# A fused window-attention and mixture block: another order for one exponential, one normalisation and one group of scores

**Trace summary.** How to read it: one execution, slowest core, us unless ns; L and a number is a source line. 1 busy time by engine, 2 the same in 40 slices (tenths; PEclk the granted TensorE clock), 3 DMA queues, 4 the chain that set the end, 5 groups by cost and what they waited for, 6 DMA issues and landing times.

```text
span 4983.3 us, 169500 instructions
## 1 busy us (share of the span) xinstructions
PE 4602.7 (92%) x65156; PEld 3544.4 (71%) x65156; DVE 3672.7 (74%) x9383; ACT 2997.9 (60%) x6016; POOL 2171.0 (44%) x2444
## 2 busy tenths in 40 slices
PE   6999999999999999999999999999999999999998
PEld 4777777777777777777777777777777777777776
DVE  7777777777777777777777777777777777777775
ACT  4666566656665666656655665566656665666564
POOL 2444444444444444444444444444444444444444
PEclk9999999999999999999999999999999999999999
DMA  1111111111111111111111111111111111111110
GB/s 45 31 28 25 26 31 27 26 26 31 27 27 26 31 27 27 25 31 27 27 25 31 27 27 25 31 26 27 25 31 26 27 25 31 26 27 25 28 29 14
DMA packets 233688, 137.70 MB, mean 28 GB/s; under 512 B 183515, under 2 KB 233563, under 8 KB 233660
## 3 DMA queue, kind: packets, MB, share of 16 engines
q1 hardware_dynamic: 230760, 135.70, 11.3%
q10 hardware_dynamic: 2900, 1.61, 0.1%
HBM read 40.85 MB, written 19.27 MB: 12 GB/s over the span
## 4 chain that ended last, share of the span: by engine, by line
PE 64%; DVE 25%; issue 9%; DVEq 1%; POOL 0%; ACT 0%; DMA 0%; SPq 0%; POOLq 0%
PE mm L378 19%; PE mm L488 12%; PE ps_s L420 9%; PE mm L405 6%; DVE rowsum L816 5%; PE mm L457 5%; PE mm L447 4%; PE mm L431 4%; DVE that L783 3%; DVE prob L799 3%; DVE prob L820 2%; PE mm L389 2%; DVE rowmax L806 2%; DVE rowinv L818 2%; DVE st L766 2%
## 5 line engine op out<-in xcount | busy, mean ns | idle before, releaser
L1027 POOL TENSOR_TENSOR biased<-yb,b2s 128x384 f32<-128x384 f32 x512 | 518.5, 1013 | 2190.9 <-ACT yb L633 2190.9
L488 PE MATMUL mm<-w2s,hT 128*64 128x96 f32 x21504 | 1204.8, 257 | 3.0 <-ACT yb L633 3.0
L488 PEld LDWEIGHTS mm<-w2s,hT 128*64 128x64 f32 x21504 | 1150.6, 145 | 12.7 <-issue 4.0
L691 ACT ACTIVATE hT<-mm,drop 128x392 f32<-128x392 f32 x1536 | 811.0, 587 | 298.1 <-PE mm L378 293.3
L799 DVE SCALAR_TENSOR_TENSOR prob<-ps_s,score_scale,bias 128x392 f32<-128x392 f32 (+1 forms) x1024 | 486.5, 517 | 314.8 <-PE ps_s L420 314.8
L633 ACT ACTIVATE yb<-mm 128x384 f32<-128x384 f32 x512 | 251.4, 491 | 697.2 <-PE mm L488 697.2
L420 PE MATMUL ps_s<-kd,q 128*64 128x196 f32 x6144 | 639.5, 337 | 5.0 <-DVE prob L799 5.0
L447 PEld LDWEIGHTS mm<-probT,vd 128*64 128x64 f32 x12288 | 403.9, 138 | 324.8 <-ACT probT L633 275.5
L447 PE MATMUL mm<-probT,vd 128*64 128x49 f32 x12288 | 464.6, 225 | 145.2 <-ACT probT L633 143.7
L1033 POOL TENSOR_TENSOR weighted<-biased,gate 128x384 f32<-128x384 f32 x512 | 521.9, 1019 | 48.5
L420 PEld LDWEIGHTS ps_s<-kd,q 128*64 128x64 f32 x6144 | 418.1, 135 | 168.2 <-DVE prob L799 87.7
(11 more groups left out here) (126 smaller groups left out, 8019.0 us busy)
## 6 DMA issues: line engine op xcount, KB each, us to landing
kd<-k SPq DMA_DIRECT2D x512, 147.0 KB, 2.9
x_in<-in_x SPq DMA_DIRECT2D x384, 42.0 KB
xr<-in_x SPq DMA_DIRECT2D x384, 42.0 KB
out<-acc SPq DMA_DIRECT2D x384, 42.0 KB
x_in<-in_x SPq DMA_DIRECT2D x128, 21.0 KB
xr<-in_x SPq DMA_DIRECT2D x128, 21.0 KB
out<-acc SPq DMA_DIRECT2D x128, 21.0 KB
w1s<-in_w ACTq DMA_DIRECT2D x1, 576.0 KB
```

The lines of the kernel that those rows point to most:

```text
L488: ins = nc.tensor.matmul(ps_h[SLOT * odd:SLOT * odd + SLOT, t * C:(t + 1) * C], hT[:, e * EC + j, at:at + SLOT], w2s[:, e * EC + j, :], st ...
L691: done(u, f"up{n}", nc.scalar.activation(hT[:, n, 0:T], ps[:, 0:T], ACT.Gelu, scale=drop[:, 1:2]))
L1027: nc.gpsimd.tensor_tensor(biased[:, :, :], yb[e % 2][:, :, :], b2s[:, e:e + 1, :].broadcast_to([128, TILES, C]), ALU.add).then_inc(biased_ ...
```

**Timings so far.**

- time, median of 3 runs: 4987.45 us (4987.34 to 4987.8)
- the profiled execution: time, span: 4985.2 us, 4983.3 us
- TensorE matmul, weight load busy: 4602.7 us (92%), 3544.4 us (71%)
- VectorE, ScalarE, GpSimd busy: 3672.7 us (74%), 2997.9 us (60%), 2171.0 us (44%)
- mean granted TensorE clock: 0.966
- chain of waits, by engine: PE 64%, DVE 25%, issue 9%

**Reference program.**

```python
x = x + conv_ref(ln_c(x))                 # x: (16, 56, 56, 96)
t = x.reshape(16, 56 * 56, 96)
x = (t + ffn_ref(ln_t(t))).reshape(x.shape)

def conv_ref(x):                          # shifted 7x7 window attention, 12 heads of 32
    x = roll(x, (-3, -3))
    q, k, v = split(x @ w_qkv.T, 3)       # then cut into windows of 49 tokens
    dots = q @ k.T * 32 ** -0.5 + pos_emb[rel] + mask
    out = (softmax(dots) @ v) @ w_out.T + b_out
    return roll(out, (3, 3))

def ffn_ref(x):                           # 4 experts of 96 -> 384 -> 96, top 2 kept
    p = softmax(x @ gate_w + gate_b)
    masked = p * top2_mask(p)
    masked = masked / (sum(masked) + 1e-9)
    h = gelu(x @ w1[e] + b1[e])
    y = h @ w2[e] + b2[e]
    return sum_e(masked[e] * y)
```

**Patch.** Three steps move. On ScalarE the last exponential of a strip, `exponentials(d + 2, 3)`, goes from ahead of the second copy of transposed probabilities to behind it and behind three copies of a key and a query chunk. The second normalisation (statistics, centring, scaling on VectorE, transposition on TensorE, its copy on ScalarE) goes behind steps of the attention on each engine; on TensorE its transposition goes behind `values(u, 0)`, `down(2)`, `turn_probs` of the third pair and `queries(u, (1, 2))`. The first scores of the next strip go ahead of the last attention on TensorE, and their logits go ahead of the last output copy on VectorE. With these the gate scores go behind the second values, all up-projections go behind the last attention, in groups of 3, 4 and 5, and on GpSimd the second expert's sum goes ahead of the reciprocal root of the second normalisation. The order of the banks follows.

```diff
-FRONT = ["y", "T1", "k0", "k1", "k2", "q0", "T2", "v0", "q1", "q2", "gate", "v1", "v2", "v3"]
+FRONT = ["y", "T1", "k0", "k1", "k2", "q0", "v0", "q1", "q2", "T2", "v1", "gate", "v2", "v3"]
@@ TensorE, turn(d)
                 if attended:
                     attend(made, d + 2, 1)
-                if up:
-                    second_norm(u, d + 1)
                 if prepared:
                     values(u, 0)
                 down(2)
                 if attended:
                     turn_probs(made, d + 2, 2)
                 if prepared:
                     queries(u, (1, 2))
+                if up:
+                    second_norm(u, d + 1)
                 if attended:
                     attend(made, d + 2, 2)
+                if prepared:
+                    values(u, 1)
                 if up:
                     gate_scores(u)
-                if prepared:
-                    values(u, 1)
                 down(3)
                 if attended:
                     turn_probs(made, d + 2, 3)
                 if prepared:
+                    scores(u, d + 3, 0)
                     values(u, 2)
-                if up:
-                    ffn_up(u, (0,))
                 if attended:
                     attend(made, d + 2, 3)
                 if prepared:
                     values(u, 3)
-                for p, ns in enumerate(((1, 2), (3, 4, 5), (6, 7, 8), (9, 10, 11))):
+                for p, ns in ((1, (0, 1, 2)), (2, (3, 4, 5, 6)), (3, (7, 8, 9, 10, 11))):
                     if up:
                         ffn_up(u, ns)
                     if prepared and p < 3:
                         scores(u, d + 3, p)
@@ ScalarE, turn(d)
                 if attended:
-                    exponentials(d + 2, 3)
                     probT_copy(d + 2, 1)
                 if prepared:
                     chunk_copies(u, "k", k, (2,))
                     chunk_copies(u, "q", q, (0,))
-                if up:
-                    tT_copy(u)
+                if attended:
+                    exponentials(d + 2, 3)
                 if prepared:
                     values_copy(u, 0, d + 3)
                 down(2)
                 if attended:
                     probT_copy(d + 2, 2)
                 if prepared:
                     chunk_copies(u, "q", q, (1, 2))
+                if up:
+                    tT_copy(u)
+                if prepared:
+                    values_copy(u, 1, d + 3)
                 if up:
                     gate_exponentials(u, d + 1)
-                if prepared:
-                    values_copy(u, 1, d + 3)
                 down(3)
                 if attended:
                     probT_copy(d + 2, 3)
                 if prepared:
                     values_copy(u, 2, d + 3)
-                if up:
-                    gelus(u, (0,))
-                if prepared:
                     values_copy(u, 3, d + 3)
                 if up:
-                    gelus(u, range(1, UP))
+                    gelus(u, range(UP))
@@ VectorE, turn(d)
                 if attended:
                     probabilities(d + 2, 1)
-                if up:
-                    norm_stats(x1, st2, mv2, stats2, mean2, d + 1)
-                    centre(that, x1, mv2, mean2, centred2, d + 1)
                 if attended:
                     logits(d + 2, 3)
                     outputs_copy(d + 2, 0)
                     probabilities(d + 2, 2)
                 if up:
+                    norm_stats(x1, st2, mv2, stats2, mean2, d + 1)
+                    centre(that, x1, mv2, mean2, centred2, d + 1)
+                if attended:
+                    outputs_copy(d + 2, 1)
+                if up:
                     normalise(that, rs2, rstd2, centred2, that_done, d + 1)
                 if attended:
-                    outputs_copy(d + 2, 1)
                     probabilities(d + 2, 3)
...
                 if up:
                     gate_logits(u, d + 1)
                     gate_weights(d + 1)
+                if prepared:
+                    logits(d + 3, 0)
                 if attended:
                     outputs_copy(d + 2, 3)
-                if prepared:
-                    logits(d + 3, 0)
@@ GpSimd, turn(d)
                 if valid(d):
                     combine(d, 0)
+                    combine(d, 1)
                 if valid(d + 1):
                     root(mv2, ve2, rs2, 1, mean2, var2, rstd2, d + 1)
                     copied(pool, Uses(d), "y")
-                if valid(d):
-                    combine(d, 1)
```

More of the change, by code:

```diff
@@ L741, in turn @@
                 if up:
-                    gate_exponentials(u, d + 1)
+                    tT_copy(u)
                 if prepared:
                     values_copy(u, 1, d + 3)
+                if up:
+                    gate_exponentials(u, d + 1)
                 down(3)
```

**Outcome.** New time over old: 0.9687, so faster.

The changed kernel takes 4829.71 us against 4986.07 us, medians of 8 runs each; the ratio is 0.9687, with a 95% interval from 0.9676 to 0.9697. It is faster by 156 us, where 306 us were forecast, and the time lies above the range.

What follows compares the result with a forecast made beforehand. TensorE, busy for 92% of the span, was taken to bound the kernel: 4987 us less its two waits of 335 us gives 4652 us, and with 30 us kept back for new waits 4680 us, between 4645 and 4780 us.

Steps and rivals of the forecast that it cites:

- The two waits of TensorE: Waits for the transposed-probabilities copy before an attention (143.7 us) and for the second normalisation (191.2 us); both should vanish.
- at most some 0.5: Second normalised tile: wanted 1.51 us after the old arrival and at most some 0.5 us more, for one VectorE output copy.
- Their sum, 335 us: TensorE's two waits, 1.13 and 1.51 us a turn, together 335 us, come off 4987 us, giving 4652 us.
- 30 us for new waits: 30 us of the gain kept back for short new waits, at the moved transposition's bank and at the gate.
- a turn of 34.8 us: Turn length that VectorE, 74% busy, was said to be able to follow.
- The rival: Turn's tail: gate wait 1.63, logits 0.95 and 0.77 us; all 3.35 us on TensorE gives 5077 us; slower: 0.04.
- The clock's share: TensorE's clock, granted at 0.97 on average with a dip about every 150 us, was taken as unchanged.

**Why the prediction had the direction right and the size wrong.**

The main cause of the measured outcome is the granted clock of TensorE, not the shorter schedule. Of the 156 us gained, 131 us are turns in which the clock had fallen to half and no longer does; the undisturbed turn went from 37.37 to 37.17 us only, 25 us in all. That a fuller stretch alone brings this was shown by leaving the old order as it was and letting TensorE repeat two products in its two gaps: with about 1.2 us more work a turn the turns stayed at 37.38 us, the half clock disappeared from the steady turns, and the kernel took 4858.6 us against 5054.7 us on the same chip. The schedule gave so little because three small operations of the gate on VectorE became 2.04 us a turn longer beside GpSimd's additions.

Point by point:

- *The two waits of TensorE would go.* Right: 143.7 us for the transposed probabilities and 191.2 us for the second normalisation are gone from the steady turns. The margin of the second was small. Counted from the residual addition, the normalised tile is ready after 15.02 us in place of 13.41, so 1.6 us later and not at most some 0.5; TensorE comes to it 3.1 us later than before and finds it ready by less than 0.2 us.
- *Their sum, 335 us, would come off the time, less 30 us for new waits.* This step failed: the undisturbed turn became 0.20 us shorter where 2.4 us were forecast. Five new waits sum to 337 us. The prediction took the rest of the turn as fixed work of TensorE, and VectorE, being 74% busy, as able to follow a turn of 34.8 us. But a busy share does not say whether a chain runs through an engine. Before the change VectorE's steps followed one another without a real pause from the output projection to the normalised tile, and both waits were two views of that one chain: with only the last exponential moved, the first wait fell to 0.21 us, the second grew to 2.37 us, and the turn stayed at 37.38 us. Nor was it enough to break this chain in one place, as the change did, since the turn's next chain through VectorE was nearly as long.
- *New waits would cost 30 us, at the bank of the moved transposition and at the gate.* Their places were named, and these two measure 37.0 and 68.1 us. Missed were the wait for the last output copy (103.2 us), the one for the keys' transfer (83.9 us) and the one for the first logits (45.0 us).
- *Why the new chain is long.* The largest part was in no row of before. The gate's computation now falls together with GpSimd's sum of the fourth expert, and three operations on 64 elements per partition take 1.02, 0.98 and 0.73 us in place of 0.23 us each: 2.04 us a turn. With the fourth expert's sum held until the gate was done but for its last product, the turn was 35.87 us and the kernel took 4666.8 us, 163 us less than the changed kernel, as 1.30 us a turn foretell. The schedule was forecast to give 306 us and gave 25 us; of the 281 us missing, this overlap ate the larger part. The Trainium skill, "SBUF — State Buffer", section "Who interferes with whom", says that a VectorE instruction with two SBUF inputs contends with a GpSimd instruction that reads SBUF. The same page of the Trainium skill, in its section "Summary: rules for kernel authors", says that the one issued second is blocked until the first finishes. For the additions and products on 384 elements the trace agrees: each of the three ends within 0.1 us of the end of one of them, and all three read two SBUF operands. It does not agree for every GpSimd instruction: in the kernel before, the first of the three took 0.22 us while GpSimd was half through its reciprocal root of 1.02 us on four elements.
- *A smaller part* is the later statistics. VectorE waits 1.01 us for the first attention and 0.88 us for GpSimd's reciprocal root, and the sum of input and bias that GpSimd makes behind the root holds back the queue from which the keys are spread. With the statistics ahead of the last logits again the turn was 36.59 us, 0.58 us less, or 74 us in all. The two parts were not tried together; if they add up, some 40 of the 281 us stay unexplained.
- *The rival.* The prediction feared that VectorE's wait of 1.63 us for GpSimd at the gate, the logits and the output copy would fall on TensorE. The place was right. The wait itself almost vanished (6.9 us in all), because VectorE is now busy, slowly, while it would have waited; of the tail, TensorE paid 0.83 + 0.37 = 1.20 us a turn, not 3.35 us.
- *The clock's share was taken as unchanged.* This step failed too, in the other direction: the mean granted clock rose from 0.966 to 0.997. The dips had been seen, but not asked what TensorE did before each. In the turns in which it fell, the clock did so during the second of the two waits of 1.07 and 1.49 us, with 0.9 us of work between them.

The two misses partly cancel. Without the clock the change would have gained 25 us, a twelfth of the forecast. The forecast direction came true mainly by a term that the prediction had set to nothing, and that part of it was luck.

What stays open is why the clock fell in two of four turns and not in every one, although each has the same two waits, and what arrangement of the same idle time is safe. The changed kernel waits as long in all, in five pieces over some 14 us, and keeps its clock. With only the last exponential moved, waits of 0.21 and 2.37 us close together lowered it in fewer turns than 1.07 and 1.49 us did. That the spread of the new waits is what spares the clock is therefore argued for the changed kernel, and shown only for filled gaps.

**What to carry to other kernels.**

Before a wait of the busiest engine is counted as a gain, follow back what releases it: if the releasing engine has run without a pause since the last time that it waited for the busiest one, the wait measures a chain through both engines and will move, not go. When a step moves on VectorE, look at what GpSimd does at the new time: here operations with two SBUF operands went from 0.23 us to as much as 1.02 us. And measure the length of single turns and not only their mean: here two turns in four were at half clock in part, and that was five sixths of what the change gained.

**What the runs showed of the hardware that was not expected.**

With two waits of TensorE of 1.07 and 1.49 us, 0.9 us of work apart, the granted clock fell to 0.50 in two of every four turns, for about 7 and 3.5 us. Adding about 1.2 us of repeated products there made the kernel faster, 4858.6 against 5054.7 us. The kernel before took 4986.1 us in one set of runs (mean clock 0.966) and 5054.7 us in another, taken to be on another chip (0.950), while the kernel with filled gaps took, in the second, what the turn lengths of the first foretold. A schedule improvement can bring the lower clock back: with a turn shorter by 0.58 us the mean clock was 0.986, and some 50 of 74 us were given back. A GpSimd addition on 384 elements held up a small VectorE operation with two SBUF operands until it ended (0.23 to 1.02 us), a GpSimd reciprocal root of 1.02 us on four elements did not (0.22 us).
